# One VectorE maximum over two neighbouring PSUM banks, where the kernel's planner finds two free

### What does this kernel compute?

```python
# x: (1, 4096, 256); H = 16 heads, hd = 16
qkv = (normed @ Wqkv + bqkv).reshape(B, S, 3, H, hd)
q, k = rotary(q), rotary(k)
scores = einsum('bhqd,bhkd->bhqk', q, k) / sqrt(hd)
scores = where(causal, -inf, scores)
attn = softmax(scores)                 # needs each row's maximum
attn_out = einsum('bhqk,bhkd->bhqd', attn, v)
...                                    # Wo, layer norm, gelu network W1/W2
return x + s * silu(experts(xn))
```

### What was edited?

The planner may take a **pair** of jobs: two heads with the same queries and keys (an even head and the next), placed in two banks with neighbouring numbers. VectorE then waits for both and reduces both with one instruction; both banks come free when it ends. The pair of banks taken is the one whose later bank comes free first. What may stand behind a score tile grows from nought to three single jobs to the eight lists in `JOBS_BEHIND`, where a 2 is a pair, and the number of states kept for each cell of the search goes from 8 to 5. The matmuls, their number and their shapes stay as they are; their order and banks come from the new plan.

```diff
-LAG, SPREAD, KEPT_STATES = 6, 4, 8
+LAG, SPREAD, KEPT_STATES = 6, 4, 5
+JOBS_BEHIND = ((), (1,), (1, 1), (1, 1, 1), (2,), (2, 1), (1, 2), (2, 2))
...
+    def claim_neighbours(x):
+
+        time = {bank: free for free, bank in x[FREE]}
+        pairs = [(max(time[bank], time[bank + 1]), bank) for bank in time if bank + 1 in time]
+        if not pairs:
+            return None
+        _, first = min(pairs)
+        x[FREE] = [one for one in x[FREE] if one[1] not in (first, first + 1)]
+        banks.extend((first, first + 1))
+        return [(time[bank], bank) for bank in (first, first + 1)]
...
-    def reduce(x, made, columns, bank):
+    def reduce(x, made, columns, *emptied):
         x[DVE_AT] = max(x[DVE_AT], made + PE_TO) + REDUCE + columns * REDUCE_COLUMN
-        release(x, x[DVE_AT] + FROM_DVE, bank)
+        for bank in emptied:
+            release(x, x[DVE_AT] + FROM_DVE, bank)
...
+        elif paired:
             for t in range(2):
-                reduce(x, made[t], width * len(hs), both[t][1])
+                made = stream(x, "rows", t, CH * COLUMN, WEIGHTS, both[t][0])
+            reduce(x, made, 2 * CH, bank, other)
...
-            for before in range(4):
-                if before and x:
-                    x, more = logged(lambda: job(x))
-                    used = used + more
+            reached = {(): (x, used)}
+            for before in JOBS_BEHIND:
+                if before:
+                    x, used = reached[before[:-1]]
+                    if x:
+                        x, more = logged(lambda: job(x, before[-1] == 2))
+                        used = used + more
+                    reached[before] = x, used
...
                 def reduce_job(m, off, job):
                     j, hs, kc = job
+                    if off - 1 in paired:
+                        return
...
+                    if off in paired:
+                        dve.wait_ge(maxed, off + 2)
+                        out, scores = MX[:, m % 4, first:first + 2 * n, kc], ps[:, bank:bank + 2, 0:n * w]
+                        if n == 2:
+                            out, scores = out.rearrange("p (b t) -> p t b", t=2), scores.rearrange("p t (b n) -> p t b n", b=2)
+                        nc.vector.tensor_reduce(out, scores, AX.X, ALU.max).then_inc(reduced, 2)
+                        return
```

More of the change, by code:

```diff
@@ L825, in activate, with job @@
         return x[ACT_AT] + FROM_ACT
-    def job(x):
+    def job(x, paired):
         if x[OPS] == len(starts):
             return None
+        first, m, (j, hs, kc) = starts[x[OPS]]
+        diagonal = j is not None and kc == steps[m][1]
+        if paired and (j is None or hs[0] % 2):
+            return None
         x = x[:]
-        first, m, (j, hs, kc) = starts[x[OPS]]
-        x[OPS] += 1
-        free, bank = claim(x)
+        if paired:
+            both = claim_neighbours(x)
+            if both is None:
+                return None
+        else:
+            both = [claim(x) for _ in range(2 if diagonal else 1)]
+        x[OPS] += 2 if paired and not diagonal else 1
+        (free, bank), (_, other) = both[0], both[-1]
         if j is None:
             reduce(x, stream(x, "whole", None, CH * COLUMN, NARROW_WEIGHTS, free), CH, bank)
[L836 to L839, removed]
+        elif diagonal:
+            width = P * (j + 1)
             for t in range(2):
@@ L844, in job @@
                 made = [stream(x, "rows", t, TILE * len(hs) * COLUMN, MASK_WEIGHTS, 0) for t in range(2)]
+            if paired:
+                reduce(x, made[1], 2 * width * len(hs), bank, other)
+            else:
+                for t in range(2):
+                    reduce(x, made[t], width * len(hs), both[t][1])
+        elif paired:
             for t in range(2):
-                reduce(x, made[t], width * len(hs), both[t][1])
+                made = stream(x, "rows", t, CH * COLUMN, WEIGHTS, both[t][0])
+            reduce(x, made, 2 * CH, bank, other)
+        else:
+            reduce(x, stream(x, "rows", hs[0] % 2, CH * COLUMN, WEIGHTS, free), CH, bank)
         if x[OPS] == len(starts) or starts[x[OPS]][1] > m:
@@ L896, in plan_products @@
     x[FREE] = [(0.0, bank) for bank in range(POOL_BANKS)]
+    lead = []
     while x[OPS] < op_at(j_base[1] + LEAD):
-        x = job(x)
+        y = job(x, True)
+        lead.append(2 if y else 1)
+        x = y or job(x, False)
     rows(x)
@@ L943, in plan_products @@
         state = state[1]
-    return plan[::-1], lead_banks + [bank for some in used[::-1] for bank in some]
+    return lead, plan[::-1], lead_banks + [bank for some in used[::-1] for bank in some]
 def attend(nc, io, scratch, keep):
@@ L968, in attend @@
               if n % 2 == 0 or job[0] is None or job[2] < steps[m][1]]
-    plan, banks = plan_products(steps, units, jobs, j_base, starts, rows_at)
+    lead, plan, banks = plan_products(steps, units, jobs, j_base, starts, rows_at)
     made = list(itertools.accumulate(halves for _, halves in plan))
@@ L975, in attend, with place_jobs @@
     next_bank, next_start = iter(banks), iter(starts)
[L977 to L983, removed]
+    paired = set()
+    def place_jobs(sizes):
+        for size in sizes:
+            off, m, (j, hs, kc) = next(next_start)
+            diagonal = j is not None and kc == steps[m][1]
+            if size == 2:
+                paired.add(off)
+                if not diagonal:
+                    next(next_start)
+            for n in range(2 if diagonal or size == 2 else 1):
+                job_bank[off + n] = next(next_bank)
+    place_jobs(lead)
     score_bank[0] = next(next_bank)
@@ L1175, in max_job @@
                         pe.wait_ge(*freed[bank])
-                    freed[bank] = reduced, off + 1
+                    freed[bank] = reduced, off + (2 if off in paired else 1)
                     if j is None:
@@ L1279, in _, with ask @@
                 asked = 0
-                def ask(count):
+                def ask(sizes):
                     nonlocal asked
[L1284 to L1288, removed]
+                    for size in sizes:
+                        i, job = starts[asked][1:]
+                        for _ in range(1 if size == 1 or job[2] == steps[i][1] else 2):
+                            max_jobs(*starts[asked])
+                            asked += 1
+                ask(lead)
                 max_rows(0, 0, 1)
@@ L1366, in reduce_job @@
                     j, hs, kc = job
+                    if off - 1 in paired:
+                        return
+                    bank = job_bank[off]
                     if j is None:
                         dve.wait_ge(maxed, off + 1)
-                        take_counts(ps[:, job_bank[off], :], kc).then_inc(reduced, 1)
+                        take_counts(ps[:, bank, :], kc).then_inc(reduced, 1)
                         return
@@ L1372, in reduce_job @@
                     first = HG * j + hs[0]
+                    if off in paired:
[5 more added lines that the diff above has]
+                        return
                     dve.wait_ge(maxed, off + 1)
-                    nc.vector.tensor_reduce(MX[:, m % 4, first:first + 2 * n - 1:2, kc], ps[:, job_bank[off], 0:n * w].rearrange("p (h n) -> p h n", h=n),
+                    nc.vector.tensor_reduce(MX[:, m % 4, first:first + 2 * n - 1:2, kc], ps[:, bank, 0:n * w].rearrange("p (h n) -> p h n", h=n),
                                             AX.X, ALU.max).then_inc(reduced, 1)
```

### What did one profiled run look like?

The page is one execution under the profiler, slowest core; times in us unless marked ns, Lnnn a source line. Parts: engine busy times, 40 slices in busy tenths (PEclk is TensorE's granted clock), DMA queues, the critical chain, the costliest instruction groups (busy, mean ns, idle before and its releaser), DMA issues. The chain is left out here.

```text
span 2169.0 us, 50126 instructions
## 1 busy us (share of the span) xinstructions
PE 2084.1 (96%) x18844; PEld 1329.1 (61%) x18844; DVE 1913.9 (88%) x3755; ACT 1498.1 (69%) x2930; POOL 215.0 (10%) x287
## 2 busy tenths in 40 slices
PE   3999996999999999999999999999999989999998
PEld 2898984555455455455444544454444469998998
DVE  6989896999999999999999999999998446678887
ACT  4633331478788888888888888988988955554443
POOL 3111111010021300000000000000000000002444
PEclk9999996899999999999999999999999999999999
DMA  6232326212011111110002120010100054442322
GB/s 162 88 135 97 123 109 131 67 37 61 18 43 41 57 53 38 36 48 13 13 13 72 37 76 24 2 24 24 16 20 8 5 165 155 155 146 76 101 77 87
DMA packets 138306, 143.78 MB, mean 66 GB/s; under 512 B 36168, under 2 KB 101320, under 8 KB 137976
## 3 DMA queue, kind: packets, MB, share of 16 engines
q1 hardware_dynamic: 132624, 129.68, 20.6%
q0 software_dynamic: 3072, 8.39, 1.1%
q10 hardware_dynamic: 2432, 3.28, 0.5%
HBM read 88.17 MB, written 51.02 MB: 64 GB/s over the span
## 5 line engine op out<-in xcount | busy, mean ns | idle before, releaser
L1374 DVE TENSOR_REDUCE attn_MX<-psB 128x1 f32<-128x512 f32 (+3 forms) x2176 | 1286.4, 667 | 51.2 <-PE psB L1188 45.0
L1347 ACT ACTIVATE attn_PB<-psB 128x512 f32<-128x512 f32 (+3 forms) x2304 | 1120.5, 570 | 190.1 <-PE psB L1241 136.1
L1188 PE MATMUL psB<-KS,attn_QS 52*128 52x512 f32 (+3 forms) x1152 | 336.6, 441 | 19.6 <-DMA KS<-picking_rows 19.0
L1241 PE MATMUL psB<-attn_QS,KS 52*128 52x512 f32 (+3 forms) x1152 | 351.0, 433 | 1.0 <-ACT attn_PB L1347 0.7
L1188 PE MATMUL psB<-attn_KS,attn_QS 52*128 52x512 f32 (+3 forms) x1152 | 319.5, 417 | 0.0
L1241 PE MATMUL psB<-attn_QS,attn_KS 52*128 52x512 f32 (+3 forms) x1152 | 314.7, 436 | 0.1
L1262 PE MATMUL psB<-attn_PB,V 128*32 128x256 f32 (+5 forms) x3840 | 311.6, 411 | 0.1
L1262 PE MATMUL psB<-attn_PB,attn_V 128*32 128x256 f32 (+4 forms) x3912 | 307.9, 405 | 0.6 <-ACT attn_PB L1347 0.5
L1241 PEld LDWEIGHTS psB<-attn_QS,KS 52*128 52x128 f32 x1152 | 163.2, 184 | 205.0 <-DVE attn_MX L1374 117.8
L1241 PEld LDWEIGHTS psB<-attn_QS,attn_KS 52*128 52x128 f32 x1152 | 144.7, 184 | 186.4 <-DVE attn_MX L1374 84.9
L1188 PEld LDWEIGHTS psB<-KS,attn_QS 52*128 52x128 f32 x1152 | 169.5, 191 | 47.7 <-DVE attn_MX L1374 20.7
(11 more groups left out here) (238 smaller groups left out, 3131.1 us busy)
## 6 DMA issues: line engine op xcount, KB each, us to landing
W<-in_w SPq DMA_DIRECT2D x18, 1024.0 KB, 5.4
qk_parts<-proj_PT SPq DMA_DIRECT2D x32, 512.0 KB, 2.8
attn_QS<-qk_parts SPq DMA_DIRECT2D x192, 64.0 KB
v_rows<-proj_VA SPq DMA_DIRECT2D x32, 256.0 KB, 2.0
attn_KS<-qk_parts SPq DMA_DIRECT2D x96, 64.0 KB, 2.6
KS<-qk_parts SPq DMA_DIRECT2D x90, 64.0 KB, 2.7
XN<-in_x SPq DMA_DIRECT2D x8, 512.0 KB, 9.2
rows_by_place<-proj_ZR SPq DMA_DIRECT2D x32, 128.0 KB, 2.4
```

What stands on the lines that cost most here:

```text
L1188: mm = nc.tensor.matmul(ps[:, bank, at * width:(at + 1) * width], QS[rows, i % 4, b, j * P:(j + 1) * P], KS[w][rows, b, kc * CH:kc * CH + ...
L1241: mm = nc.tensor.matmul(ps[:, bank, r * P:CH], KS[w][rows, b, kb * P:(kb + 1) * P], QS[rows, i % 4, b, r * P:CH], start=True, stop=(kb < T ...
L1347: nc.scalar.activation(PB[:, u % RING, h, r * P:CH], ps[:, score_bank[s], r * P:CH], ACT.Exp, scale=HD ** -0.5).then_inc(expd, 1)
L1374: nc.vector.tensor_reduce(MX[:, m % 4, first:first + 2 * n - 1:2, kc], ps[:, job_bank[off], 0:n * w].rearrange("p (h n) -> p h n", h=n), A ...
```

### How fast was the old version?

| | |
|---|---|
| median of 3 runs | 2171.49 us (2169.0 to 2175.51) |
| profiled execution | 2170.69 us, span 2169.0 us |
| PE busy | 2084.1 us (96%) |
| DVE busy | 1913.9 us (88%) |
| ACT busy | 1498.1 us (69%) |
| L1374 DVE maximum of a bank | x2176, 1286.4 us busy |
| L1347 ACT exponential | x2304, 1120.5 us busy |
| L1262 PE weighing | x7752, 619.5 us busy (311.6 + 307.9) |

### Faster or slower?

The kernel now needs 0.82% more time.

The changed kernel takes 2189.63 us (median of 5 runs, 2189.56 to 2195.93) against 2171.49: 18.1 us more, ratio 1.0082 with a 95% interval of 1.0064 to 1.0100. It became slower. Some executions of the kernel before that ran beside the experiments took 2177 to 2190 us at a lower granted clock, so the ratios given with the first four experiments come out smaller than their medians, and the medians are compared.

The account below looks back on a forecast made before the run. VectorE, with hardly a gap from 1000 to 1250 us, was taken to bound the kernel, TensorE right beside it. About half of a 40 to 53 us saving was to reach the end: 2171 - 22 = 2149 us, range 2118 to 2174.

Parts of the forecast that it names:

- TensorE's work is unchanged: In attention, TensorE keeps the same work when reductions are paired, so it takes back part of VectorE's 40 to 53 us.
- about half of the saving reaches the end: Of the 40 to 53 us saved on VectorE, about half, 22 us, shortens the whole kernel.
- TensorE stands right beside VectorE: From 1000 to 1250 us TensorE is nearly as limiting: a round recurs every 1.89 us, reductions take 1.83 us.
- The size of the saving: On VectorE, half to two thirds of 2176 reductions paired, about 73 ns saved per pair, 40 to 53 us.
- The way to the other side: Score matmuls wait for banks freed late, 15 ns on each of 2304 tiles, about 2184 us; slower by over 0.3%: 0.13.
- The range: For the whole kernel's time, 2118 to 2174 us around the predicted 2149 us.

Follow-up runs that it names:

- the first four experiments: Kernel before with 5 kept states, 2173.3 us; changed kernel with 8 kept states, 2180.3 us, with 16, 2173.9 us, with its pairs reduced singly, 2197.4 us.

### Why was the prediction wrong?

**The main cause.** The planner's search lost good orders of TensorE. Its ranking of half-finished plans gives VectorE's time full weight; placing two jobs in neighbouring banks lowers that term at once, so plans with pairs push out plans that change less often between rows (scores, jobs) and columns (weighing). The changed kernel goes into weighing 857 times instead of 804, and between the first and the last weighing it takes 17.7 us longer, 0.33 us for each on average; at the planner's own prices, with no waiting at all, its order is 15.5 us longer. With the ranking's weight on VectorE halved and 346 pairs kept, the kernel took 2175.5 us instead of 2189.6, and the same ranking without pairs 2174.4. The smaller number of half-finished plans that the search keeps (5 for 8), part of the same change, makes it worse: with 8 the paired kernel took 2180.3 us and with 16 it took 2173.9; without pairs, going from 8 to 5 cost 3.0 us by the medians, which the ratio cannot tell from nothing.

**Step "TensorE's work is unchanged".** This is the one that failed. The products were the same, but their order is an output of the planner, and so is which halves of a weighing are joined into one matmul (7520 records instead of 7752, the same columns). The order is work: each further change goes with about a third of a microsecond on average. Part of that is waiting for other engines: with the same order and the pairs reduced one bank at a time, the stretch from the first weighing to the last took 1362.4 us instead of 1355.8. The prediction counted a VectorE saving against a fixed TensorE schedule, when the edit rewrote the schedule and cut the search that makes it.

**Step "about half of the saving reaches the end".** It does not reach it. With pairs and without, under the same ranking and number of states, the times are 2175.5 and 2174.4 us. With the changed plan kept and its pairs reduced one bank at a time, the kernel took 2197.4 us: about 24 us more of VectorE time, together with banks that come free earlier, cost 7.7 us in that plan, while the worse order costs far more. That TensorE stands right beside VectorE was read rightly from a steady round of scores, jobs and weighing (1.89 us on TensorE, 1.83 us of it taken by reductions); the conclusion should have been that a VectorE saving alone buys nearly nothing.

**The size of the saving** was too large in both factors. Half to two thirds of the reductions were to be paired, for 40 to 53 us; it was 373 pairs of 1088, 34%. One pair was to save 73 ns, from busy time over count (609 ns); where reductions follow one another without waiting they take 598 ns and pairs 1131, so it saves 65. Together 24 us.

**The way to the other side** had the place right (shorter rounds) and nearly the time, 2184 us for the measured 2189.6, but not the reason, so the near hit is luck: it blamed banks held until the end of the longer reduction. With 346 pairs that all hold their banks so long, and another ranking, the kernel took 2175.5 us, 1.1 more than without pairs; and with each bank of the changed plan freed after a reduction of its own it did not get faster but 7.7 us slower, the extra VectorE time included.

**The range**, up to 2174 us, gave a rewritten plan no room. A kernel whose order is found by a heuristic search can land elsewhere for any edit of its search: without any pair, cutting the kept states moved the median by 3.0 us, and with the weight halved as well by 3.2.

**Left open.** 16 kept states without pairs were not run (the planner's own model ends at 1377.9 us there, 1377.6 with pairs), so whether pairs are worth anything under a wide search is known only from the model. Of the changed kernel's loss, 2.7 us lie ahead of ScalarE's first copy of a step's weighed sums, where TensorE's clock falls back once; how the rest divides between changes and waiting is read from one trace of each kernel.

### What carries over to other kernels?

When a change gives a scheduler a new choice, look first at what ranks its partial plans: a move that improves a term which is not the bottleneck can crowd out what matters, and a saving on an engine then comes back as a loss on another. Run the planner of both kernels and compare its own end and its number of mode changes before pricing any instruction; here it showed 1392.8 against 1381.5 us and 828 against 777 rounds, the right side, with 11.3 us for the measured 18.1. Never change the width of a search together with its moves, if their effects are to be told apart. Where two engines are both full, price a saving on one at nearly nothing until the other is shown to have room.

### What did the hardware show that was not expected?

Behind a short wait of TensorE at the start of attention its clock falls back. Windows of the kernel before and of the changed one (length, busy us of PE, PEld, DVE, ACT, POOL with counts, granted clock, DMA share, GB/s; a granted clock of 0.50 is 1.2 GHz and 1.00 is 2.4 GHz), each followed by TensorE's first score product:

```profile
396.00:400.00 4.00, 4.00 (x37) 3.63 (x37) 3.56 (x6) 1.87 (x2) 0.00 (x0) 0.50 0.07 7
400.00:404.00 4.00, 3.75 (x36) 3.02 (x35) 0.95 (x2) 1.18 (x3) 0.00 (x0) 0.86 0.46 106
404.00:414.00 10.00, 9.95 (x78) 4.39 (x77) 10.00 (x18) 7.22 (x14) 0.00 (x0) 1.00 0.01 3
402.31 0.46 PE L1241 MATMUL psB<-attn_QS,KS 52*128 52x512 f32 x1 [0.25 <-DMA attn_QS<-attn_RS]
```

```profile
396.00:400.00 4.00, 4.00 (x41) 4.00 (x39) 1.21 (x2) 1.11 (x1) 0.00 (x0) 0.50 0.25 54
400.00:404.00 4.00, 2.35 (x20) 1.66 (x18) 0.69 (x1) 1.03 (x3) 0.00 (x0) 0.93 0.29 69
404.00:414.00 10.00, 10.00 (x48) 4.24 (x47) 7.87 (x12) 5.03 (x10) 0.00 (x0) 0.51 0.01 2
402.47 0.46 PE L1285 MATMUL psB<-attn_QS,KS 52*128 52x512 f32 x1 [1.65 <-DMA attn_QS<-attn_RS]
```

The clock rises in both before the first scores, and in the changed kernel it falls again behind them. Ahead of the scores the kernel keeps TensorE busy with 56 matmuls that serve nothing else, while a transfer brings the first row maxima. With pairs VectorE has these maxima at 392.0 us instead of 394.1, but the first scores begin no earlier, so those matmuls end too soon: TensorE is idle for 1.65 us instead of 0.25, and its mean clock from 404 to 414 us is 0.51 instead of 1.00. ScalarE's first copy of a step's weighed sums comes at 455.0 us instead of 452.3.

The other traces fit the wait and not the pairs as such. With the changed plan kept and its pairs reduced one bank at a time there is no such wait, the clock stays up and the first copy comes at 453.2 us. Without pairs, with the ranking's weight on VectorE halved, the wait is 1.03 us and the clock stays up. With pairs it is 2.47 us (8 kept states), 2.88 us (half the weight) and 3.12 us (16 kept states), and the clock falls back each time, the first copy coming at 453.0, 453.1 and 455.0 us. And it happens without any pair. The kept trace of the kernel before with 5 states is of an execution that took 2193.3 us instead of the median 2173.3:

```profile
403.45 0.76 PE L1241 MATMUL psB<-attn_QS,KS 52*128 52x512 f32 x1 [2.33 <-DMA attn_QS<-attn_RS]
404.00:458.00 54.00, 54.00 (x311) 24.46 (x307) 37.82 (x62) 25.52 (x51) 0.00 (x0) 0.50 0.00 1
```

Here the clock stays at 0.50 for the next 54 us, the first copy comes at 472.1 us, and from there to the last copy it is 1292.6 us, as in the kernel before (1291.4): nearly the whole excess lies in this one stretch. Why it lasts that long in this execution is not shown.

The Trainium skill's page "TensorE: Matmul & The Clock Gate", section "Part 1: The HAM clock gate (the "warmup" mystery)", has the clock follow how busy TensorE has been. The rows agree for the fall: TensorE was busy for 2.35 of the 4 us ahead of it, against 3.75 where the clock stayed up.

A reduction over 1024 PSUM columns has a latency of 1219 ns against 683 for 512, so about 147 ns of a latency are fixed (2 x 683 - 1219), but only 65 ns are saved when two are joined (2 x 598 - 1131): the rest is hidden while reductions follow closely. Busy time over count, 609 ns here, is neither the latency nor the pace.
